# Reordering GpSimd in cross attention, and pairing the half tiles of self attention

**Profiler page.** One profiled execution on the slowest core, in us unless ns is written; L12 is line 12 of the kernel. 1 busy time (PEld: TensorE's weight loads), 2 busy tenths in 40 slices (PEclk: granted clock), 3 DMA queues, 4 the chain that ended last, 5 costly groups with the idle time before them and its releaser, 6 DMA issues. The chain is left out here.

```text
span 1214.2 us, 33040 instructions
## 1 busy us (share of the span) xinstructions
PE 1090.8 (90%) x12735; PEld 960.4 (79%) x12735; DVE 726.5 (60%) x1434; ACT 546.0 (45%) x1073; POOL 421.2 (35%) x601
## 2 busy tenths in 40 slices
PE   4999999999999788898787876699979999999998
PEld 3899999899978666666555555599958999998998
DVE  4655445567458678778756654366634554455665
ACT  3665566323244255454456555122316655663231
POOL 3534432211145332433335546233234345431000
PEclk8999999999999899999999888799989999999999
DMA  6223222300000000000011111311112233221000
GB/s 233 46 44 77 52 43 43 103 20 5 12 27 26 10 5 2 2 3 2 1 37 45 35 45 45 109 49 44 49 49 54 53 81 66 60 43 36 18 26 26
DMA packets 56705, 52.40 MB, mean 43 GB/s; under 512 B 4552, under 2 KB 49168, under 8 KB 56528
## 3 DMA queue, kind: packets, MB, share of 16 engines
q1 hardware_dynamic: 54784, 47.21, 15.2%
q0 software_dynamic: 1632, 4.46, 1.1%
q10 hardware_dynamic: 240, 0.06, 0.0%
HBM read 26.28 MB, written 8.65 MB: 29 GB/s over the span
## 5 line engine op out<-in xcount | busy, mean ns | idle before, releaser
L525 POOL TENSOR_TENSOR p_e<-p_e,p_inverse 128x1024 f32<-128x1024 f32 x48 | 91.4, 1904 | 203.9 <-DVE p_inverse L521 203.9
L505 DVE TENSOR_REDUCE p_top<-psum 128x16 f32<-128x1024 f32 x64 | 78.1, 1220 | 136.1 <-PE psum L933 122.9
L464 PE MATMUL psum<-p_xh,w_h 128*128 128x256 f32 x512 | 146.0, 285 | 4.4 <-PEq L221 2.3
L466 PE MATMUL psum<-p_xh,w_l 128*128 128x256 f32 x512 | 144.9, 283 | 0.0
L465 PE MATMUL psum<-p_xl,w_h 128*128 128x256 f32 x512 | 144.8, 283 | 0.0
L464 PE MATMUL psum<-w_h,p_hid_h 128*128 128x256 f32 (+1 forms) x358 | 103.7, 290 | 0.3 <-DVE x L2519 0.3
L464 PEld LDWEIGHTS psum<-p_xh,w_h 128*128 128x128 f32 x512 | 98.2, 192 | 6.8 <-issue 3.5
L466 PE MATMUL psum<-w_h,p_hid_l 128*128 128x256 f32 (+1 forms) x358 | 101.0, 282 | 0.0
L465 PE MATMUL psum<-w_l,p_hid_h 128*128 128x256 f32 (+1 forms) x358 | 101.0, 282 | 0.0
L582 ACT ACTIVATE p_pt<-psum 128x512 f32<-128x512 f32 x128 | 70.2, 594 | 67.3 <-PE psum L573 67.3
L464 PE MATMUL psum<-w_h,p_oh 128*128 128x256 f32 (+1 forms) x304 | 95.4, 314 | 3.5 <-POOL p_ol L562 3.5
(11 more groups left out here) (267 smaller groups left out, 3077.7 us busy)
## 6 DMA issues: line engine op xcount, KB each, us to landing
p_vals<-p_staged SPq DMA_DIRECT2D x64, 256.0 KB, 4.5
w_raw<-in_w SPq DMA_DIRECT2D x24, 256.0 KB, 3.8
w_raw<-in_w SPq DMA_DIRECT2D x8, 536.0 KB, 3.5
w_raw<-in_w SPq DMA_DIRECT2D x8, 384.0 KB, 3.3
sorted_in<-x SPq DMA_DIRECT2D x17, 128.0 KB, 1.9
sorted_out<-x SPq DMA_DIRECT2D x17, 128.0 KB, 1.7
raw_w<-in_w SPq DMA_DIRECT2D x4, 512.0 KB, 7.0
out<-x SPq DMA_DIRECT2D x8, 256.0 KB, 2.1
```

The costliest lines, as they stand in the source:

```text
L464: pe.matmul(out, sh, mh, start=start, stop=False)
L466: return pe.matmul(out, sl, mh, start=False, stop=stop)
L505: dve.tensor_reduce(self.top[:, k, :], self.scores(k), AX.X, ALU.max).then_inc(self.top_done, 1)
L525: pool.tensor_tensor(self.e[:, k], self.e[:, k], wide(self.inverse[:, k, :], 2, SEQ), ALU.mult)\
```

**Starting point.**

- time, median of 3: 1214.04 us
- profiled execution: 1215.96 us, its span 1214.2 us
- busy, whole span: PE 90%, DVE 60%, ACT 45%, POOL 35%
- self attention, 560 to 580 us: PE 17.61, DVE 16.81, ACT 10.87, POOL 6.76 us; clock 1.00
- cross attention, first steps, 640 to 660 us: PE 18.31, DVE 13.66, ACT 12.69, POOL 11.77 us; clock 0.92
- cross attention, later steps, 660 to 680 us: PE 15.18, DVE 12.34, ACT 10.98, POOL 11.54 us; clock 0.91
- cross attention, 700 to 720 us: PE 14.50, DVE 11.63, ACT 9.91, POOL 10.49 us; clock 0.83

**Task.**

```python
x = rms_norm(hidden_states, ln_in_w)
mixed = jnp.where(vm, x @ v_qkv, x @ l_qkv)
q, k, v = jnp.split(mixed, 3, axis=-1)             # 16 heads of 16
q, k = apply_rotary(q, k, position_ids, l)
ctx = sdpa(q, k, v, causal=True)                   # softmax over 64 keys
hidden_states = residual + jnp.where(vm, ctx @ v_dense, ctx @ l_dense)
ci = rms_norm(hidden_states, ln_post_cross_w)
cq = heads(ci @ cq_w, NH, CHD)                     # 16 heads of 8
ck, cv = split(encoder_outputs @ ckv_w)
cctx = sdpa(cq, ck, cv, causal=False)
hidden_states = hidden_states + cctx @ cdense_w
mi = rms_norm(hidden_states, ln_post_attn_w)
... # two experts, each token takes one
```

**Modification.** The norm's buffers exist twice, one set for even and one for odd phases. Cross attention's GpSimd inverts the norm of block t + 2 and brings the context of t + 1 right after the low part of the turned rows, then splits weights, then scatters block t - 1 (before: context, inversion, low parts, scatter of t - 2, split). Self attention's TensorE projects queries and keys of both half tiles, then turns both halves' exponentials, then weighs; its PSUM ring, ScalarE and VectorE follow that order. The last gated attention's head inverts the norm and brings the context before its second gather, and the memory gate's tail takes the next phase's statistics earlier.

```diff
@@ -176,10 +176,10 @@
         self.rank = sb("rank", [P, TILES], I32)
         self.pick = sb("pick", [P, SORTED], I32)
         self.w_raw = sb("w_raw", [P, max(CHUNK)])
-        self.bn = sb("bn", [P, BT, 6])
-        self.mv = sb("mv", [P, BT, 2])
-        self.ve = sb("ve", [P, 3, BT])
-        self.rstd = sb("rstd", [P, BT])
+        self.bn = [sb(f"bn{i}", [P, BT, 6]) for i in range(2)]
+        self.mv = [sb(f"mv{i}", [P, BT, 2]) for i in range(2)]
+        self.ve = [sb(f"ve{i}", [P, 3, BT]) for i in range(2)]
+        self.rstd = [sb(f"rstd{i}", [P, BT]) for i in range(2)]
         self.spare = sb("spare", [P, 3])
         self.phase_sems, self.front_sems = [], []
         self.ahead, self.front = False, None
@@ -295,6 +295,7 @@
 
     def __init__(self, core, n, kind, eps, xn, ring, last_job, ready=None):
         self.core, self.kind, self.eps, self.xn, self.ring, self.last = core, kind, eps, xn, ring, last_job
+        self.bn, self.mv, self.ve, self.rstd = (part[n % 2] for part in (core.bn, core.mv, core.ve, core.rstd))
         self.stats_done = core.sem(f"n{n}_stats")
         self.mean_done = core.sem(f"n{n}_mean")
         self.var_done = core.sem(f"n{n}_var")
...
@@ -842,11 +843,11 @@
             def head():
                 gather(0)
                 bring_mask(0)
+                bring_context(0)
+                norm.invert(pool, 0)
                 gather(1)
-                norm.invert(pool, 0)
-                bring_context(0)
+                norm.invert(pool, 1)
                 gather(2)
-                norm.invert(pool, 1)
                 if n == 0:
 
                     raw = core.raw_w0[:, WCOLS[0] - W_ATT["wo"]:]
...
@@ -1588,10 +1589,10 @@
 
             def tail():
                 split_rows(NB - 1)
+                front.norm.stats(dve, 0)
                 fuse(NB - 2)
                 split_weighted(NB - 1)
                 scale_fused(NB - 2)
-                front.norm.stats(dve, 0)
                 front.norm.normalise(dve, 0)
                 fuse(NB - 1)
                 front.turned.low_of_bank(dve, 0)
@@ -1650,7 +1651,7 @@
     xh, xl = turned.xh, turned.xl
     ring1 = Ring(core, "s1_", (4, 5), [("qk0", 1), ("qk1", 1), ("rt0", 2), ("v0", 2), ("rt1", 2), ("v1", 2)])
     ring2 = Ring(core, "s2_", (6, 7),
-                 [("pt00", 1), ("pt01", 1), ("av0", 1), ("pt10", 1), ("pt11", 1), ("av1", 1), ("d0", 1), ("d1", 1)])
+                 [("pt00", 1), ("pt01", 1), ("pt10", 1), ("pt11", 1), ("av0", 1), ("av1", 1), ("d0", 1), ("d1", 1)])
     qkv = [w.rearrange("p (c m) -> p c m", c=XC) for w in core.weight(n, "qkv")]
     dense = [w.rearrange("p (c m) -> p c m", c=DC) for w in core.weight(n, "dense")]
     soft = Softmax(core, n, place, ring2, ["pt01", "pt11"])
@@ -1821,10 +1822,10 @@
 
             def step(u):
                 project_qk(u, 0)
+                project_qk(u, 1)
                 turn_probabilities(pe, core, soft, ring2, u - 1, 0)
-                project_qk(u, 1)
+                turn_probabilities(pe, core, soft, ring2, u - 1, 1)
                 weigh(u - 1, 0)
-                turn_probabilities(pe, core, soft, ring2, u - 1, 1)
                 turn_qk(u, 0)
                 project_values(u, 0)
                 weigh(u - 1, 1)
@@ -1842,6 +1843,7 @@
                 keep_clock(pe, core, 2, 10)
                 for k in range(BT):
                     turn_probabilities(pe, core, soft, ring2, NB - 1, k)
+                for k in range(BT):
                     weigh(NB - 1, k)
                 front.turned.transpose(pe, 0)
                 for k in range(BT):
@@ -1894,8 +1896,8 @@
 
             def step(u):
                 keep_probabilities(act, core, ring2, pt, u - 1, 0)
+                keep_probabilities(act, core, ring2, pt, u - 1, 1)
                 keep_output(u - 1, 0)
-                keep_probabilities(act, core, ring2, pt, u - 1, 1)
                 keep_qk(u, 0)
                 keep_values(copy, 0, u, 0)
                 keep_output(u - 1, 1)
@@ -1907,9 +1909,9 @@
 
             def tail():
                 keep_probabilities(act, core, ring2, pt, NB - 1, 0)
-                keep_output(NB - 1, 0)
                 front.norm.scale_rows(act, 0)
                 keep_probabilities(act, core, ring2, pt, NB - 1, 1)
+                keep_output(NB - 1, 0)
                 keep_output(NB - 1, 1)
                 front.turned.scale(act, 0)
                 front.turned.high(act, 0)
@@ -1984,9 +1986,9 @@
 
             def step(u):
                 rotate(u, 0)
+                rotate(u, 1)
                 norm.stats(dve, u + 1)
                 outputs(u - 1, 0)
-                rotate(u, 1)
                 keep_values(copy, 1, u, 0)
                 norm.normalise(dve, u + 1)
                 outputs(u - 1, 1)
@@ -2075,16 +2077,18 @@
                     soft.low(pool, t, k, ol[:, tile(k)], oh[:, tile(k)])
 
             def late(t):
-                bring_context(t)
-                norm.invert(pool, t + 1)
                 if t:
                     low_outputs(t - 1)
                 turned.low(pool, t + 1)
-                if t >= 2:
-                    scatter(t - 2)
+                if t + 2 <= NB:
+                    norm.invert(pool, t + 2)
+                    bring_context(t + 1)
                 following.split(pool, t, cleared)
+                if t:
+                    scatter(t - 1)
 
             def head():
+                bring_context(0)
                 pool.memset(vals[:, :, :, :], 0.0).then_inc(cleared, 1)
                 pool.memset(per_head[:, :, :, :, :], 0.0).then_inc(selected, 1)
                 soft.begin(pool)
@@ -2093,12 +2097,12 @@
                     for s in range(2):
                         pool.memset(per_head[64 * s:64 * s + 64, e, e, s, :], 1.0).then_inc(selected, 1)
                 pool.wait_ge(selected, 5)
+                norm.invert(pool, 1)
                 late(0)
 
             head()
             for t in range(1, NB):
                 late(t)
-            scatter(NB - 2)
             low_outputs(NB - 1)
             scatter(NB - 1)
 
```

More of the change, by code:

```diff
@@ L309, in stats @@
             row = c.x[:, bass.ds(t * BT + k, 1), :].squeeze(1) if src is None else src[:, k, :]
-            dve.bn_stats(c.bn[:, k, :], row).then_inc(self.stats_done, 1)
+            dve.bn_stats(self.bn[:, k, :], row).then_inc(self.stats_done, 1)
         dve.wait_ge(self.stats_done, BT * t + BT)
@@ L313, in stats @@
         for k in range(BT):
-            dve.bn_aggr(c.mv[:, k, :], c.bn[:, k, :]).then_inc(self.mean_done, 1)
+            dve.bn_aggr(self.mv[:, k, :], self.bn[:, k, :]).then_inc(self.mean_done, 1)
     def invert(self, pool, t):
         c = self.core
-        mean, var = c.mv[:, :, 0], c.mv[:, :, 1]
+        mean, var = self.mv[:, :, 0], self.mv[:, :, 1]
         eps, half = c.col(self.eps), c.col("minus_half")
@@ L322, in invert @@
         if self.kind == "layer":
-            pool.tensor_tensor(c.ve[:, 2, :], var, eps, ALU.add).then_inc(self.var_done, 1)
+            pool.tensor_tensor(self.ve[:, 2, :], var, eps, ALU.add).then_inc(self.var_done, 1)
         else:
-            pool.tensor_tensor(c.ve[:, 0, :], mean, mean, ALU.mult).then_inc(self.var_done, 1)
+            pool.tensor_tensor(self.ve[:, 0, :], mean, mean, ALU.mult).then_inc(self.var_done, 1)
             pool.wait_ge(self.var_done, n * t + 1)
-            pool.tensor_tensor(c.ve[:, 1, :], c.ve[:, 0, :], var, ALU.add).then_inc(self.var_done, 1)
+            pool.tensor_tensor(self.ve[:, 1, :], self.ve[:, 0, :], var, ALU.add).then_inc(self.var_done, 1)
             pool.wait_ge(self.var_done, n * t + 2)
-            pool.tensor_tensor(c.ve[:, 2, :], c.ve[:, 1, :], eps, ALU.add).then_inc(self.var_done, 1)
+            pool.tensor_tensor(self.ve[:, 2, :], self.ve[:, 1, :], eps, ALU.add).then_inc(self.var_done, 1)
         pool.wait_ge(self.var_done, n * t + n)
-        pool.tensor_tensor(c.rstd[:, :], c.ve[:, 2, :], half, ALU.pow).then_inc(self.rstd_done, 1)
+        pool.tensor_tensor(self.rstd[:, :], self.ve[:, 2, :], half, ALU.pow).then_inc(self.rstd_done, 1)
     def normalise(self, dve, t):
@@ L339, in normalise @@
             row = c.x[:, bass.ds(t * BT + k, 1), :].squeeze(1)
-            r = c.rstd[:, k:k + 1]
+            r = self.rstd[:, k:k + 1]
             if self.kind == "layer":
-                dve.tensor_scalar(self.xn[:, k, 0, :], row, c.mv[:, k, 0:1], r, ALU.subtract, ALU.mult).then_inc(self.xn_done, 1)
+                dve.tensor_scalar(self.xn[:, k, 0, :], row, self.mv[:, k, 0:1], r, ALU.subtract, ALU.mult).then_inc(self.xn_done, 1)
             elif self.kind == "rms":
@@ L358, in scale_rows @@
             row = c.x[:, bass.ds(t * BT + k, 1), :].squeeze(1)
-            act.activation(self.xn[:, k, 0, :], row, ACT.Copy, scale=c.rstd[:, k:k + 1]).then_inc(self.xn_done, 1)
+            act.activation(self.xn[:, k, 0, :], row, ACT.Copy, scale=self.rstd[:, k:k + 1]).then_inc(self.xn_done, 1)
 class Turned:
@@ L1207, in _ @@
         def _(pool):
```

(4 more changed lines are left out.)

**After the run.** The edit saved 3.2% of the run time.

The changed kernel takes 1173.94 us (median of 4 runs, 1172.99 to 1174.8) against 1213.16 us for the kernel before, a ratio of 0.9675 with a 95% interval of 0.9657 to 0.9692: 39 us less. The forecast was 1192 us with 1203 and 1183 as its bounds.

What follows compares the result with a forecast made beforehand. TensorE was taken to set cross attention's pace; in self attention TensorE was 88% busy, VectorE 84%. Savings of 15 + 2 + 4 + 1 = 22 us off 1214 gave 1192 us, between 1183 and 1203.

Steps and rivals of the forecast that it cites:

- an inverted norm that GpSimd makes too late: Cross attention: GpSimd inverts the norm only after scatters and split; ScalarE idles 3.76 us, TensorE loses 3.41, six waits 16.8.
- the weights' split and the scatters together: Cross attention: GpSimd's two scatters and weight split (2.47 us) precede the inversion; the change puts both behind it.
- the first failed term: Cross attention: 2 us saved on matmuls that run at the lower clock after each wait.
- 15 us for the waits: Cross attention: 15 us of TensorE's 16.8 us of waits for the second half's probabilities counted as saved.
- about 11 us of work for GpSimd in a step: Cross attention: GpSimd's work stays about 11 us in a step of about 14 without the wait.
- the second failed term: Self attention: projecting both halves first fills TensorE's first wait; 0.6 us less in each of seven steps, 4 us.
- four turned banks through two PSUM banks: Self attention: four turned banks in a row through two PSUM banks bring new short waits on ScalarE.
- Boundaries: Stage boundaries: earlier inversions give about 1 us, more likely in the last gated attention's head than elsewhere.
- The strongest way to the other side: Scatters hold TensorE at cross attention's output projection 3 us a step, paired turns cost self attention 1; about 1219 us.

**Why the direction was right and the size was not.**

**The main cause.** The change made the kernel faster by 39 us because of two stages that it really shortens. GpSimd's new order in cross attention alone took 28.1 us off (24.5 us of it within the stage, 154.2 to 129.7 us), and self attention's new order alone took 13.1 us off (the stage went from 187.7 to 174.5 us). The product of their ratios, 0.9665, is the whole change's 0.9675 within its interval.

**Cross attention, mechanism.** The prediction said that ScalarE idles 3.76 us for an inverted norm that GpSimd makes too late, and TensorE 3.41 us behind it. That held: with the inversion in front the waits fell from 16.8 to 0.4 us. It also blamed the weights' split and the scatters together. Moving the scatters is enough for most of it: with them alone put behind the inversion, and the split left in front, the steps took 14.07 us instead of 18.05, and the kernel 22.7 us less. The trace of before held this, since its one step with a split but no scatter took 13.9 us without the wait. That the split alone would not have done it too isn't shown.

**Cross attention, size: the first failed term.** The prediction took 15 us for the waits and 2 us for the lower clock after them, 17 in all; the stage gave 24.5. The clock was the mis-sized term. With the wait kept and idle matmuls put into it, the granted clock over five steps rose from 0.87 to 1.00, the step fell from 18.05 to 16.63 us, and the stage fell by 7.7 us, not 2. That leaves 16.8 us of the 24.5 for the waits themselves, just what they came to in the trace of before, where the prediction counted 15. The row that should have warned stood in the table before: clock 0.83 to 0.92 in this stage, and, in the timeline, matmuls that took 0.41 us just after a wait (at 667.86 and 668.07 us) and 0.27 for the same line and shape 3 us later. In a step 16.63 us became 13.7 when the wait went too, 2.9 us for a wait of 3.2. The stage's end belongs to the clock as well: the last two weighings of first half tiles stood 13.1 us apart before, 10.6 with the waits filled and 10.95 with the new order. The Trainium skill, "TensorE: Matmul & The Clock Gate", Part 1, says that the gate passes half or all of the clock's pulses by how busy the array has lately been. By that rule a wait filled with matmuls should keep the clock, and this run agrees, with 0.87 against 1.00. The prediction's other figure for this stage, about 11 us of work for GpSimd in a step, was read too high (38.77 us in four steps after, 9.7 in each), and nothing came of it.

**Self attention: the second failed term, and the larger miss in proportion.** The prediction named waits of 1.24 us on TensorE and 1.23 us on VectorE and then guessed 0.6 us a step, 4 us in all. Measured were 1.9 us a step (22.33 to 20.43) and 13.1 us. Two things went wrong. First, it priced one wait of TensorE and left the others at nothing, though they stand in the same steps of the same trace. Of a step's 22.33 us TensorE waited 1.24 for the divided exponentials, 0.68 before it turned the next block's rows, 0.37 for the rounded output and 0.17 for the rotation, 2.46 us in all; after the change it waited 0.58 for the divided exponentials and 0.25 for ScalarE's copy, 0.83 us. The first wait did shrink by about the 0.6 us that were guessed (1.24 to 0.58). The other three, 1.22 us, went as well. Over seven steps TensorE's waits fell from 18.2 to 6.4 us and VectorE's from 29.7 to 16.0 us, 11.8 and 13.7 us less, on both sides of the measured 13.1.

Second, it feared four turned banks through two PSUM banks as a new cost. The waits on ScalarE did come, but at 0.25 us a step, and without the pairing it is worse: with the projections and rotations in a row but the turns unpaired, the second half's turn waited 0.66 us for the bank that the first half's rounded output still held, the weighing waited 1.03 us, and the stage gained only 3.3 us of its 13.2. Of the missing 9.9 us about half is the step at the full clock (21.2 against 20.43 us), the rest three steps in which the granted clock fell and that took 1.5 us more. In the paired order the same two places wait 0.58 and 0.25 us:

```profile
525.97 1.09 PE L574 MATMUL psum<-cols,p_e 128*128 128x128 f32 x8 [0.58 <-POOL p_e L526]
527.30 0.65 PE L1773 MATMUL psum<-p_pt,p_vals 128*32 128x64 f32 x32 [0.25 <-ACT p_pt L583]
```

**What closes the loop.** VectorE has more idle time than TensorE, but its order alone is not the cause: with its two rotations put first and TensorE left as it was, the kernel took 1216.34 us against 1215.84, and VectorE's idle time only moved from the rounded output to the values (12.5 to 18.3 us) and the rotations (0 to 10.5 us). The loop runs through both engines: TensorE has to reach the values sooner, and VectorE has to have freed their bank by then, which its second rotation does; the change does both. TensorE's new order without VectorE's was not run.

**Boundaries.** The prediction gave them 1 us. In the last attention's head the first turned rows came 7.8 us after the phase's first matmul instead of 9.3. But its first scores came after 21.2 us, and with the old head in the six experiments after 21.2 to 22.0 us (22.4 in the profile of before), so no gain of it is seen at the scores. The boundary edits were not run alone; the two stages explain the whole change without them.

**The strongest way to the other side** had the scatters hold up TensorE at the output projection. In one step of the kernel after, the scatters end at 651.68 us and the first low half of the outputs starts at 651.71: there was no room to spare, but for the second low half GpSimd itself was idle for 1.28 us until ScalarE had rounded the output, and no wait of TensorE on it stands in the steps. The one wait of TensorE for a low half stands in the stage's tail, 3.5 us before and 2.6 us after.

**What stays open.** Why the unpaired order loses the full clock in some of its steps and not in others was not taken apart; its longest waits of TensorE are 1.0 us and look alike in both kinds. Whether the split of the weights, moved alone, would have removed the waits in cross attention is open too.

**What to carry to other kernels.**

Before pricing a wait on TensorE, look at the granted clock of the stretch: here a wait of 3.2 us in a step of 18 cost another 1.4 us afterwards, and idle matmuls in the wait got that back without touching its cause. Let an in-order helper engine do the small piece that others wait for ahead of its long pieces; a step that lacks one of the long pieces shows what moving that piece would be worth. Where a loop runs through two engines, sum every wait of both over a whole step before pricing one of them, and be ready for a reordering of one engine alone to move the idle time and not to remove it.

**What the runs showed of the hardware.**

- The clock of TensorE fell after waits of 3.2 to 3.4 us in each of five steps (granted 0.87 over them; the same matmul took 0.41 us instead of 0.27) and stayed at 1.00 with fourteen matmuls of 512 columns in the same place.
- It also fell to 0.93 in some steps whose longest wait was 1.03 us, while the kernel before, with waits up to 1.24 us in its steps, kept 1.00: the length of the longest wait alone doesn't tell.
- Issuing one indirect DMA of 128 rows occupied GpSimd for 0.96 to 1.06 us (the first of the phase for 1.23), two of them with the gaps for 2.3 to 2.5 us, about as much as splitting 128x1072 elements into their low half (2.47 us).
